# Moving the first half-copy of the routed rows two places up in ScalarE's written order

### What is the reference?

```python
xg = xf[dispatch]                                   # 8 experts x 97 rows
gate = jax.nn.silu(jnp.einsum('ech,ehi->eci', xg, rg))
up = jnp.einsum('ech,ehi->eci', xg, ru)
eout = jnp.einsum('eci,eih->ech', gate * up, rd)    # "routed rows"
contrib = eout * (w * valid)[..., None]
routed = jnp.zeros_like(xf).at[dispatch.reshape(-1)].add(contrib.reshape(-1, h))
shared = jax.nn.silu(x @ sg) * (x @ su) @ sd
return shared + SCALE * routed.reshape(b, s, h)
```

### Which lines change?

One call in ScalarE's list for the order STEP moves up by two places: `routed_out(0)` now stands between `hi(1)` and `hi(2)`. `routed_out(1)` stays behind `hi(3)`. No other engine's list changes, no instruction is added or taken away, and the waits inside `routed_out` are the same. The orders FIRST and LAST are as before.

```diff
@@ -1047,9 +1047,9 @@
                 return
             hi(0)
             hi(1)
+            routed_out(0)
             hi(2)
             hi(3)
-            routed_out(0)
             routed_out(1)
             seed(0, TO_B)
             hi(4)
```

### What did one profiled run look like?

The page is one execution under the profiler, slowest core; times in us unless marked ns, Lnnn a source line. Parts: engine busy times, 40 slices in busy tenths (PEclk is TensorE's granted clock), DMA queues, the critical chain, the costliest instruction groups (busy, mean ns, idle before and its releaser), DMA issues.

```text
span 2880.9 us, 42107 instructions
## 1 busy us (share of the span) xinstructions
PE 2801.1 (97%) x14756; PEld 2330.2 (81%) x14756; DVE 2364.3 (82%) x2957; ACT 1783.4 (62%) x2509; POOL 62.6 (2%) x74
## 2 busy tenths in 40 slices
PE   9999999999999999999999999999999999999998
PEld 8878898877777778887888877887888877777777
DVE  8857258988888888888888888888888888888888
ACT  7632224666666666666666666666666666666673
POOL 0010000000000000000000000000000000000001
PEclk9999999999999999999999999999999999999999
DMA  3011123766666666665666666667666666666676
GB/s 112 30 66 59 59 74 95 247 218 213 216 210 206 212 225 219 219 205 198 221 205 207 208 222 214 206 211 225 219 210 214 225 213 214 216 215 206 208 263 223
DMA packets 270286, 549.14 MB, mean 191 GB/s; under 512 B 16673, under 2 KB 82465, under 8 KB 269927
## 3 DMA queue, kind: packets, MB, share of 16 engines
q1 hardware_dynamic: 265954, 532.11, 56.2%
q0 software_dynamic: 3936, 14.06, 1.6%
q10 hardware_dynamic: 162, 0.08, 0.0%
HBM read 537.49 MB, written 8.70 MB: 190 GB/s over the span
## 4 chain that ended last, share of the span: by engine, by line
PE 78%; DVE 14%; issue 3%; ACT 3%; DMA 2%; ACTq 0%; SPq 0%; DVEq 0%
PE ps L2164 21%; PE ps L2167 21%; PE ps L2168 21%; DVE c_lo L1630 5%; PE ps L1928 3%; PE ps L1965 2%; PE ps L1967 2%; PE ps L1966 2%; DVE c_lo L1260 2%; ACT c_hi L736 1%; DVE raw L1247 1%; DVE raw L1243 1%; DMA raw<-in_L_ffn_su 1%; PE ps L2215 1%; PE ps L2056 1%
## 5 line engine op out<-in xcount | busy, mean ns | idle before, releaser
L1630 DVE TENSOR_TENSOR c_lo<-raw,c_hi 128x1024 fp32r<-128x1024 f32 x892 | 1055.4, 1219 | 246.3 <-ACT c_hi L871 245.3
L871 ACT CAST c_hi<-raw 128x1024 fp32r<-128x1024 f32 x892 | 903.3, 1048 | 226.0 <-PE ps L2168 83.0
L2164 PE MATMUL ps<-tok_hi,c_hi 128*128 128x314 f32 x1792 | 573.1, 320 | 62.9 <-ACT eout L960 62.5
L2168 PE MATMUL ps<-tok_hi,c_lo 128*128 128x314 f32 x1792 | 567.8, 317 | 0.0
L2167 PE MATMUL ps<-tok_lo,c_hi 128*128 128x314 f32 x1792 | 567.8, 317 | 0.0
L2164 PEld LDWEIGHTS ps<-tok_hi,c_hi 128*128 128x128 f32 x1792 | 353.7, 197 | 74.3 <-ACT eout L960 70.3
L2164 PE MATMUL ps<-c_hi,xgT_hi 128*97 128x512 f32 x1024 | 404.6, 395 | 0.0
L2168 PE MATMUL ps<-c_hi,xgT_lo 128*97 128x512 f32 x1024 | 403.1, 394 | 0.0
L2167 PE MATMUL ps<-c_lo,xgT_hi 128*97 128x512 f32 x1024 | 403.0, 394 | 0.0
L736 ACT CAST c_hi<-raw 128x1024 fp32r<-128x1024 f32 x224 | 228.7, 1049 | 215.0 <-DVE raw L1243 108.9
L2167 PEld LDWEIGHTS ps<-tok_lo,c_hi 128*128 128x128 f32 x1792 | 353.8, 197 | 1.4
(11 more groups left out here) (286 smaller groups left out, 4083.7 us busy)
## 6 DMA issues: line engine op xcount, KB each, us to landing
raw<-in_L_ffn_rg SPq DMA_DIRECT2D x256, 512.0 KB, 5.0
raw<-in_L_ffn_ru SPq DMA_DIRECT2D x256, 512.0 KB, 4.1
raw<-in_L_ffn_rd SPq DMA_DIRECT2D x256, 512.0 KB, 5.0
raw<-in_L_ffn_sg SPq DMA_DIRECT2D x64, 512.0 KB, 5.9
raw<-in_L_ffn_su SPq DMA_DIRECT2D x64, 512.0 KB, 6.5
raw<-in_L_ffn_sd SPq DMA_DIRECT2D x64, 512.0 KB, 6.8
wl<-in_L_mix_w_qkv SPq DMA_DIRECT2D x6, 2048.0 KB, 8.0
wl<-in_L_gnn_W SPq DMA_DIRECT2D x2, 2048.0 KB, 21.9
```

The lines of the kernel that those rows point to most:

```text
L871: nc.scalar.copy(c_hi[u % RING][:], raw_at_(q, r)[:]).then_inc(sem("hi_done"), 1 + (U - order.units) * (u == order.units - 1))
L1630: V.tensor_tensor(c_lo[u % RING][:], raw_at_(q, r)[:], c_hi[u % RING][:].bitcast(F32), ALU.subtract).then_inc(sem("lo_done"), 1 + (U - ord ...
L2164: m = MM(out_, l_hi, r_hi, start=first, stop=False, skip_group_check=skip)
L2168: return MM(out_, l_lo, r_hi, start=False, stop=last, skip_group_check=skip)
```

### How fast was the old version?

| what | value |
|---|---|
| runs, median (lowest to highest) | 2880.34 us (2879.47 to 2881.34) |
| the profiled execution, whole | 2882.55 us |
| its span, first to last instruction | 2880.9 us |
| mean granted TensorE clock in it | 0.984 of full speed |
| TensorE matmul busy (PE) | 2801.1 us, 97% |
| weight load busy (PEld) | 2330.2 us, 81% |
| VectorE busy (DVE) | 2364.3 us, 82% |
| ScalarE busy (ACT) | 1783.4 us, 62% |
| DMA queue of the weight loads | 532.11 MB, 56.2% of 16 engines' span |

### Did it help?

New time over old: 0.9707, so faster.

The changed kernel takes 2797.14 us (median of 4 runs, 2794.17 to 2799.27), the kernel before on the same chip 2880.84 us (4 runs): the ratio is 0.9707, with a 95% interval of 0.969 to 0.9724. I had forecast 2803, with a range of 2784 to 2838. The profiled execution of the changed kernel took 2797.45 us (span 2794.9), 85.1 us less than the 2882.55 of the one before.

The account below looks back on a forecast made before the run. TensorE was taken as the bound, losing time in waits for ScalarE's routed-row copies and the slow clock behind them. Gains of 75.4 + 2 = 77 us off 2882.55 give 2805, less 2.2 to the median: 2803 us, range 2784 to 2838.

Parts of the forecast that it names:

- The place of the copy: ScalarE's first copy starts 0.1 us behind the step before, inside 2.69 us of idle time, costing `hi(2)` nothing there.
- The sum for q = 1 to 3: In 23 steps: 44.2 us of waits, 28.9 us of slow clock and 2.3 us of restarts, together 75.4 us gained.
- A slow stretch: Behind TensorE's wait: about 3.4 us at 1.2 in place of 2.4 GHz, losing 1.7 us, in 17 steps q = 1 to 3.
- The slower distance: First matmul distance after TensorE's wait, 0.25 for 0.146 us: 23 x 0.1 = 2.3 us gained.
- The steps q = 0: In seven steps the wait moves to `turn_expert((1,))`, waiting for `tokens_lo(0)`: 16.5 us stay, gain 2 us.
- the slow clock: Behind the waits of the seven steps q = 0: 14.5 us lost, expected to stay as it was.
- rival (a): The clock of the steps q = 0 comes back too: 14.5 us more gained, 2789 us; chance 0.12.
- (b): In q = 1 to 3 something else lowers the clock, so 28.9 us of gain are missing: 2832 us; chance 0.12.
- (c): In all steps TensorE's wait only moves to another late release: 2875 to 2880 us; chance 0.04.
- (d): VectorE's chain falls behind and TensorE waits at S2 of half 0: slower, about 2898 us at 6.2 us slip; chance 0.04.

Follow-up runs that it names:

- Experiments 5 and 6: Changed kernel with VectorE's `tokens_lo(0)` ahead of `lo(4)` and `lo(5)`: 2801.2 us; with `tokens_hi(1)` and `tokens_lo(1)` moved up too: 2778.01 us.
- the second experiment: Changed kernel with `routed_out(0)` one place later, between `hi(2)` and `hi(3)`: 2826.28 us, ratio 0.9823 to the kernel before.
- the fill: Kernel before plus 12 unused matmuls ahead of TensorE's wait for the first copy: 2850.05 us; rerun with them adding to the spare bank: 2848.6 us.
- the third: Changed kernel with `routed_out(0)` one place earlier, between `hi(0)` and `hi(1)`: 2822.6 us, ratio 0.9812 to the kernel before.

### Why was the prediction right?

**The place of the copy.** Right to a tenth: I let it start 0.1 us behind the step before and cost `hi(2)` nothing; it starts 0.03 us behind, and `hi(2)` comes 0.58 us after its end, released by the sum S2. `product(1, F_A11)` does not wait in any of the 30 steps.

**The sum for q = 1 to 3.** I had 75.4 us; from each step's first matmul to the next step's, these steps give back about 76 of the 86.0 us between the two spans. Two terms were off and nearly cancel, which is luck. A wait costs 2.26 us (73.20 less 70.94), not 1.99 + 0.1: the record of the last matmul before it runs 0.16 us past the point where the next would have started. A slow stretch of 3.4 us costs 74.74 - 73.20 = 1.54 us, not 1.7: at the lower level these matmuls follow at 0.26 us, at the upper at 0.146, which is a factor of 1.8 and not 2, and half of the slow time was my price. Seventeen of them are 26 us, not 28.9. The slower distance stands in the kernel before, behind the wait at e=2 q=1:

```profile
1154.05 0.46 PE L2164 MATMUL ps<-tok_hi,c_hi 128*128 128x314 f32 x1
1154.31 0.47 PE L2167 MATMUL ps<-tok_lo,c_hi 128*128 128x314 f32 x1
1154.57 0.47 PE L2168 MATMUL ps<-tok_hi,c_lo 128*128 128x314 f32 x1
```

**The steps q = 0.** The mechanism was right: the wait moved to the second set of transposes, `turn_expert((1,))`, for `tokens_lo(0)`, 12.5 us where I had 16.5, with another 2.0 us for gathered rows that came late once and 1.7 us at the second half. Experiments 5 and 6 show that this is one chain. The size was off: seven steps gave 10 us (536.2 us in all before, 526.2 now), not 2. The term that was mis-sized is the slow clock. I left all 14.5 us of it; three stretches of 3.4 us are left, some 4.6 us, and the mean clock is 0.998 where I had 0.994. That is rival (a), in part, and it is where the 6 us between 2803 and 2797 lie. Behind it stands a reading that the rows bore out only in part: I wrote that 24 of 30 waits of 1.8 to 3.2 us lowered the clock and let every wait of q = 0 do so (one of the 30 is 0.40 us, so it is 24 of 29). The Trainium skill (TensorE: Matmul & The Clock Gate, section A second HAM failure mode: psum-queue depth-cycling) says that short idles between groups of matmuls can make the clock go back and forth between its levels. The trace agrees for three waits of 2.38 to 2.62 us; four others, of 0.30 to 1.89 us, lowered nothing, nor did 22 waits of 0.89 to 1.04 us in the second experiment.

**The rivals.** (b), that the clock falls without the wait, is refuted by the fill, and by the changed kernel, which has no slow stretch in q = 1 to 3. (c), a wait that only moves, is true of q = 0 and of nothing else. (d), VectorE's chain falling behind, did not come: its share of busy time rose from 82% to 84% and no q = 1 to 3 step waits for it. A small piece of it is there in one step q = 0 (e=2): the block for the sum S3 landed late, VectorE idled 2.20 us for it, and TensorE stood 0.92 us at the head of the step for `lo(0)`, the row for L1260 above.

```profile
1051.97 1.23 DVE L1243 TENSOR_TENSOR raw<-raw,raw 128x1024 f32<-128x1024 f32 x1 [2.20 <-DMA raw<-in_L_ffn_su]
```

### What carries over to other kernels?

A copy that frees a bank belongs at the point of the list where its engine idles anyway, not behind casts whose results are wanted later; look for the idle time just before the instruction that others wait for, and check what its own wait holds up. A wait of TensorE is to be priced with the clock behind it, and one way to see that price is to fill the wait with work that nobody needs. When a wait is taken away at one place, the next release on the same path should be moved along with it, here the token halves for another 0.66% of the time.

### What was not expected of the hardware?

Waits of nearly the same length did or did not bring the lower clock. Of the kernel before's waits of 1.84 to 1.99 us in q = 1 to 3, sixteen did and five did not; at 0.89 to 1.04 us none of 22 did (second experiment), and of two waits of 2.17 us there, both in steps q = 0, one did. In the fifth, 1.96 and 2.04 us did not, and the five from 2.44 to 2.69 us did; in the third, waits of 2.62 to 2.69 us stood in all seven steps q = 0, and only three of them had the lower clock behind them. So between 1.84 and 2.69 us the length alone does not decide; what else does is open, and was not tried.
